# Graph layer kernel: row fetches by byte address, longer reads of row numbers, and a third tile shared by two queues

### Which function is being tuned?

```python
h = jnp.maximum(_layernorm(x, axis=-1), 0.0)
node_t = h @ W_node + b_node                 # one row of 256 per node
edge_t = edge_attr_128 @ W_edge + b_edge     # one row of 256 per edge
messages = node_t[src] * edge_t
aggregated = segment_sum(messages, dst, num_segments=6250)
out = x + aggregated @ W_out + b_out
```

### Which lines change?

A table of row numbers, 320 to a block, is multiplied by 1024 on the chip during the first stage, and a row is then fetched by its byte offset into the table seen as bytes, where before it was fetched by its row number. SyncE reads 28 offsets at a time and ScalarE 19, where both read 8. The two fetched tiles of a block are now tiles 22 and 23, one pair, multiplied by one VectorE instruction. Tile 1 of every second block, from block 2 on, is fetched too, a half in each of the two blocks before its use: 40 rows a block by SyncE, 24 by ScalarE. GpSimd gathers 60 tiles in odd blocks and 59 in even ones. The last full pair of output tiles is finished inside the last stretch, the last edge tiles have semaphores of their own, and the zeroing of `aggT` and the adding of the output bias move.

```diff
-    ZP, ZD, ZA = 2048, 5120, 2048
+    ROW = 4 * D
+    SPLOAD, ACTLOAD = 28, 19
+    SPN, ACTN = P + 40, P + 24
+    ZD, ZA, ZB = 4096, 2048, 2560
...
+        table_bytes = node_table.bitcast(U8).rearrange("n d -> (n d)")
+        row_at = nc.dram_tensor("row_at", (NBLK + 2, SPN + ACTN), I32, kind="Internal").ap()
...
+        pair_rows = sb("pair_rows", [P, 2, D])
+        row_pair = [x_ring[:, 1, 1:3, :], pair_rows[:]]
+        third_rows = x_ring[:, 0, 2, :]
+        row_calc = pair_rows[0:NBLK + 2, :, :].rearrange("p t d -> p (t d)").bitcast(I32)[:, 0:SPN + ACTN]
+        sp_idx = [x_ring[0:1, 2, 2 + z, :].bitcast(I32)[:, 0:SPN] for z in range(2)]
+        act_idx = [x_ring[0:1, 1 - z, 3, :].bitcast(I32)[:, 0:ACTN] for z in range(2)]
...
+        def row_in_table(byte):
+            return table_bytes[bass.ds(byte, ROW)].rearrange("(a n) -> a n", a=1)
...
+                if v == 11:
+                    sp.dma_start(row_calc, src_rows).then_inc(rows_listed, 16)
...
+                if v == 21:
+                    sp.wait_ge(rows_scaled, 1)
+                    sp.dma_start(row_at, row_calc).then_inc(row_at_stored, 16)
...
 
-            def load_hand_indices(b, z):
-                sp.dma_start(hand_idx[:, z, :], src_hand[bass.ds(b, 1), :]).then_inc(hand_idx_loaded[z], 16)
-
-            def fetch_rows(z, first, rows=16):
-                for p in range(first, first + rows, 8):
-                    _, at = nc.values_load_multi_w_load_instructions(
-                        hand_idx[0:1, z, p:p + 8], engines=[nc.sync.engine], min_val=0, max_val=N - 1,
-                        skip_runtime_bounds_check_because="src holds row numbers of x")
-                    for k in range(8):
-                        sp.dma_start(hand[p + k:p + k + 1, z, :], node_table[bass.ds(at[k], 1), :]
-                                     ).then_inc(hand_landed[z], 16)
+            def load_sp_indices(b, z):
+                sp.dma_start(sp_idx[z], row_at[bass.ds(b, 1), 0:SPN]).then_inc(sp_idx_loaded[z], 16)
+
+            held = [None]
+
+            def fetch_rows(z, first, rows=SPN // 8):
+                for n in range(first, first + rows):
+                    if n % SPLOAD == 0:
+                        held[0] = nc.values_load_multi_w_load_instructions(
+                            sp_idx[z][0:1, n:n + SPLOAD], engines=[nc.sync.engine], min_val=0, max_val=(N - 1) * ROW,
+                            skip_runtime_bounds_check_because="src holds row numbers of x")[1]
+                    if n < P:
+                        sp.dma_start(row_pair[z][n:n + 1, 0, :].bitcast(U8), row_in_table(held[0][n % SPLOAD])
+                                     ).then_inc(sp_landed[z], 16)
+                    else:
+                        q = n - P + (0 if z else 64)
+                        sp.dma_start(third_rows[q:q + 1, :].bitcast(U8), row_in_table(held[0][n % SPLOAD])
+                                     ).then_inc(sp_third, 16)
...
-                    sp.wait_ge(msg_ready, 32 * b - 1)
-                sp.wait_ge(hand_idx_loaded[1 - z], 16 * turns)
+                    sp.wait_ge(msg_ready, 32 * b - 20)
+                sp.wait_ge(sp_idx_loaded[1 - z], 16 * turns)
                 if not (static and b in (0, NBLK - 1)):
-                    load_hand_indices(b + 2, z)
+                    load_sp_indices(b + 2, z)
                 for c in range(4):
...
                             sp.dma_start(x_res, rows_of(x, 2 * b - 4, 2)).then_inc(x_res_loaded, 16)
+                        if (c, s) == (2, 0) and z == 0 and not (static and b == 0):
+                            sp.wait_ge(msg_ready, 32 * b + 1)
+                            sp.sem_inc(third_free, 1)
                         if not (static and b == NBLK - 1):
-                            fetch_rows(1 - z, 32 * c + 16 * s)
-            load_hand_indices(1, 1)
-            load_hand_indices(2, 0)
+                            fetch_rows(1 - z, (2 * c + s) * (SPN // 8))
...
+                        continue
                     pool.indirect_dma_start(out=gathered[:, s, j, :], out_offset=None, in_=node_table,
...
                 for c in range(4):
                     pool.wait_ge(idx_staged, 4 * b + c + 1)
...
-                    gather(b, c, 1, 8 if c < 3 else 6 if isinstance(b, int) and b == 0 else 5)
+                    gather(b, c, 0, 6 if c == 1 and not (isinstance(b, int) and b == 0) else 8, c == 0 and third)
+                    gather(b, c, 1, 6 if c == 3 else 8)
             gather_block(0, False)
-            with pool.Fori(1, NBLK) as b:
-                gather_block(b, True)
+            gather_block(1, False)
+            with pool.Fori(1, NBLK // 2) as q:
+                gather_block(2 * q, True)
+                gather_block(2 * q + 1, False)
+            gather_block(NBLK - 1, True)
             pool.wait_ge(idx_staged, IT)
             gather(NBLK, 0, 0)
-            gather(NBLK, 0, 1, 4)
+            pool.wait_ge(msg_ready, 32 * NBLK - 2)
+            pool.sem_inc(gather_turn, 1)
+            for t in range(4):
+                pool.indirect_dma_start(out=gathered[:, 1, t, :], out_offset=None, in_=node_table,
+                                        in_offset=bass.IndirectOffsetOnAxis(ap=src_stage[:, 0, 8 + t:9 + t], axis=0)
+                                        ).then_inc(tail_landed[t], 16)
...
             def fetch_rows(z, first, rows):
                 for n in range(first, first + rows):
-                    if n % 8 == 0:
+                    if n % ACTLOAD == 0:
                         held[0] = nc.values_load_multi_w_load_instructions(
-                            act_idx[0:1, z, n:n + 8], engines=[nc.scalar.engine], min_val=0, max_val=N - 1,
+                            act_idx[z][0:1, n:n + ACTLOAD], engines=[nc.scalar.engine], min_val=0, max_val=(N - 1) * ROW,
                             skip_runtime_bounds_check_because="src holds row numbers of x")[1]
-                    act.dma_start(act_rows[z][n:n + 1, :], node_table[bass.ds(held[0][n % 8], 1), :]
-                                  ).then_inc(act_landed[z], 16)
+                    if n < P:
+                        act.dma_start(row_pair[z][n:n + 1, 1, :].bitcast(U8), row_in_table(held[0][n % ACTLOAD])
+                                      ).then_inc(act_landed[z], 16)
+                    else:
+                        q = n - P + 40 + (0 if z else 64)
+                        act.dma_start(third_rows[q:q + 1, :].bitcast(U8), row_in_table(held[0][n % ACTLOAD])
+                                      ).then_inc(act_third, 16)
 
             def seed_block(b, z, turns):
...
                         if (c, j) == (0, 1):
                             raw_roots(b)
...
+                if v == 17:
+                    dve.wait_ge(rows_listed, 16)
+                    nc.vector.tensor_scalar(row_calc, row_calc, float(ROW), None, ALU.mult).then_inc(rows_scaled, 1)
...
+                if (c, u, r) == (1, 1, 1) and turn:
+                    z, turns = turn
+                    dve.wait_ge(sp_landed[z], 16 * P * turns)
+                    dve.wait_ge(act_landed[z], 16 * P * turns)
+                    rows = row_pair[z]
...
-                if (c, u, r) == (3, 3, 0) and hand_turn:
-                    z, turns = hand_turn
+                if (c, u, r) == (0, 0, 0) and third_turn is not None:
                     nc.vector.tensor_tensor(msg[:, q, 0, :], ps_E[q][:, 0, :], gathered[:, s, 2 * q, :], ALU.mult)
-                    dve.wait_ge(hand_landed[z], 16 * P * turns)
-                    nc.vector.tensor_tensor(msg[:, q, 1, :], ps_E[q][:, 1, :], hand[:, z, :], ALU.mult).then_inc(msg_ready, 1)
-                elif (c, u, r) == (1, 1, 1) and hand_turn:
-                    z, turns = hand_turn
-                    nc.vector.tensor_tensor(msg[:, q, 0, :], ps_E[q][:, 0, :], gathered[:, s, 2 * q, :], ALU.mult)
-                    dve.wait_ge(act_landed[z], 16 * P * turns)
-                    nc.vector.tensor_tensor(msg[:, q, 1, :], ps_E[q][:, 1, :], act_rows[z], ALU.mult).then_inc(msg_ready, 1)
+                    dve.wait_ge(sp_third, 16 * 80 * third_turn)
+                    dve.wait_ge(act_third, 16 * 48 * third_turn)
+                    nc.vector.tensor_tensor(msg[:, q, 1, :], ps_E[q][:, 1, :], third_rows, ALU.mult).then_inc(msg_ready, 1)
...
+            def add_x(total, ready):
+                sums = ps_B[:].rearrange("p (t d) -> p t d", t=2)
+                nc.vector.tensor_tensor(sums, sums, bias2[:, 2, :, :], ALU.add).then_inc(out_biased, 1)
+                dve.wait_ge(out_biased, total)
+                nc.vector.tensor_tensor(out_sb[:], sums, x_res, ALU.add).then_inc(ready, 1)
...
+            def last_half(t):
+                dve.wait_ge(tail_landed[t], 16)
+                nc.vector.tensor_tensor(msg[:, 1, t % 2, :], ps_E[1][:, t % 2, :], gathered[:, 1, t, :], ALU.mult
+                                        ).then_inc(tail_msg, 1)
+
+            def last_quad():
```

(178 more changed lines are left out.)

41 lines of the change are left out of this document (15 added, 26 removed).

### What did one profiled run look like?

One profiled execution on the slowest core, in us unless ns is written; L12 is line 12 of the kernel. 1 busy time (PEld: TensorE's weight loads), 2 busy tenths in 40 slices (PEclk: granted clock), 3 DMA queues, 4 the chain that ended last, 5 costly groups with the idle time before them and its releaser, 6 DMA issues.

```text
span 2008.6 us, 55198 instructions
## 1 busy us (share of the span) xinstructions
PE 1727.0 (86%) x10471; PEld 1572.1 (78%) x10471; DVE 931.4 (46%) x2155; ACT 583.2 (29%) x1027; POOL 1488.7 (74%) x1574
## 2 busy tenths in 40 slices
PE   8789898898898888898888898898888888888997
PEld 6678787787787888787887887787887787877886
DVE  6354444444444444444444454444444444544543
ACT  6522232222222232232232222222222222222231
POOL 7677777777777777777777777777777777777774
PEclk9899899998998998898998999998998998999998
DMA  9755555555555555555555555555555555555553
GB/s 301 250 156 172 156 172 172 173 169 171 172 160 182 173 157 174 172 170 173 173 166 173 168 175 172 167 175 173 167 171 172 163 167 170 164 173 173 165 186 115
DMA packets 138045, 349.09 MB, mean 174 GB/s; under 512 B 36196, under 2 KB 56960, under 8 KB 137728
## 3 DMA queue, kind: packets, MB, share of 16 engines
q0 software_dynamic: 75072, 205.10, 34.9%
q1 hardware_dynamic: 50206, 132.09, 19.8%
q10 hardware_dynamic: 12450, 9.20, 1.5%
HBM read 333.42 MB, written 12.82 MB: 172 GB/s over the span
## 4 chain that ended last, share of the span: by engine, by line
SPq 25%; PE 22%; issue 18%; ACTq 14%; DMA 8%; POOL 5%; DVE 3%; ACT 3%; DVEq 1%; POOLq 0%
SPq L291 17%; ACTq L478 12%; PE ps_E L899 10%; PE ps_A L913 10%; SPq L287 5%; POOL gathered L366 5%; DMA e_sb<-in_edge 4%; ACT ps_E L438 3%; DMA gathered<-node_table,src_stage 2%; DVE msg L690 2%; SPq L279 2%; DMA x_ring<-in_x 1%; ACTq L475 1%; PE ps_B L940 1%; PE ps_E L873 1%
## 5 line engine op out<-in xcount | busy, mean ns | idle before, releaser
L366 POOL DMA_INDIRECT gathered<-node_table,src_stage x1514 | 1437.8, 950 | 486.2 <-issue 413.7
L899 PE MATMUL ps_E<-we_sb,e_sb 128*128 128x256 f32 x3224 | 933.1, 415 | 175.1 <-DMA e_sb<-in_edge 163.2
L913 PEld LDWEIGHTS ps_A<-sel,msg 128*128 128x128 f32 x6448 | 905.9, 204 | 153.1 <-DVE msg L690 63.3
L913 PE MATMUL ps_A<-sel,msg 128*128 128x80 f32 x6448 | 877.9, 282 | 88.2 <-DVE msg L690 88.0
L438 ACT COPY ps_E<-bias 128x512 f32<-128x512 f32 x802 | 472.4, 589 | 1242.4 <-issue 629.6
L899 PEld LDWEIGHTS ps_E<-we_sb,e_sb 128*128 128x128 f32 x3224 | 593.8, 204 | 244.4 <-issue 112.4
L690 DVE TENSOR_TENSOR msg<-ps_E,gathered 128x512 f32<-128x512 f32 x733 | 500.9, 683 | 236.5 <-DMA gathered<-node_table,src_stage 120.0
L699 DVE TENSOR_TENSOR aggT<-aggT,ps_A 128x160 f32 x403 | 129.6, 322 | 604.9 <-PE ps_A L913 581.8
L650 DVE TENSOR_TENSOR sel<-ps_I,rel 128x320 f32<-128x320 f32 x403 | 193.9, 481 | 42.2 <-issue 37.9
L703 DVE COPY src_stage<-src_all 128x16 int32 (+1 forms) x100 | 18.7, 187 | 153.7 <-ACT aT_sb L460 153.7
L353 POOL DMA_INDIRECT raw<-in_x,src_early x50 | 47.4, 949 | 15.1 <-issue 15.1
(11 more groups left out here) (72 smaller groups left out, 289.2 us busy)
## 6 DMA issues: line engine op xcount, KB each, us to landing
e_sb<-in_edge SPq DMA_DIRECT2D x202, 512.0 KB
hand<-node_table SPq DMA_DIRECT2D x3072, 1.0 KB
act_hand<-node_table ACTq DMA_DIRECT2D x1536, 1.0 KB
x_ring<-node_table ACTq DMA_DIRECT2D x1536, 1.0 KB
gathered<-node_table,src_stage POOLq DMA_INDIRECT x1514
x_ring<-in_x SPq DMA_DIRECT2D x12, 512.0 KB, 6.6
node_table<-msg SPq DMA_DIRECT2D x24, 256.0 KB, 5.3
x_ring<-in_x SPq DMA_DIRECT2D x23, 256.0 KB
```

The source lines that it names most:

```text
L366: pool.indirect_dma_start(out=gathered[:, s, j, :], out_offset=None, in_=node_table, in_offset=bass.IndirectOffsetOnAxis(ap=src_stage[:, c ...
L899: last = nc.tensor.matmul(ps_E[j % 4][0:TE, t, :], e_sb[:, (j // 4) % 2, c * TE:(c + 1) * TE], we_sb[:], start=False, stop=True, skip_grou ...
L913: last = nc.tensor.matmul(ps_A[u % 2][:, h, 0:WIN], msg[0:TE, j % 4, t, h * P:(h + 1) * P], sel[0:TE, u % 2, 2 * r + t, :], start=(r == 0 ...
```

### What were the times without the change?

| quantity | value |
|---|---|
| time, median of 3 | 2013.31 us (2010.94 to 2013.69) |
| the profiled execution's own time | 2010.38 us |
| its span in the trace | 2008.6 us |
| busy share: TensorE, VectorE, ScalarE, GpSimd | 86%, 46%, 29%, 74% |
| granted TensorE clock, mean | 0.926 |
| chain that ended last: SyncE queue, ScalarE queue | 25%, 14% |
| chain that ended last: TensorE, GpSimd, "issue" | 22%, 5%, 18% |
| row fetches issued by SyncE, by ScalarE | 3072, 3072 |

### Did it help?

The edit cost 15.8% of the run time.

The changed kernel took 2331.84 us (median of 4, 2320.86 to 2336.09) against 2012.12 us before in the same comparison: a ratio of 1.158 (95% interval 1.154 to 1.163), 320 us slower. The profiled execution took 2336.09 us, its span is 2334.3 us.

A forecast was written before the change was run, and what follows sets the result against it. The prediction took GpSimd's gathers to set the pace, provided SyncE and ScalarE could bear the extra rows: 2013.3 us less 15 for 12 gathers and 6 at the end gave 1992 us, range 1976 to 2040.

The forecast's parts named there:

- GpSimd sets the pace with 1.254 us a gather, and 12 gathers fewer give 15 us: Edge stage: GpSimd issues 1,514 gathers with only some 20 us of stalls; taking 12 away at 1.254 us saves 15 us.
- A byte address drops the 37 ns register operation and its gap: SyncE's row fetches: FUSED_REGOPS and a gap of about 31 ns go, taking a step from 0.384 to 0.316 us.
- The rival: SyncE's fetches: the address operation stays, 84.5 us a block against about 76, 24 blocks end near 2215 us; slower given 0.23.
- A read of 28 takes SyncE 2.1 us: SyncE's offset reads: 2.1 us for 28 numbers, 2.65 with the delay beside it, six of them 16 us.
- ScalarE comes out about as full as before: ScalarE's queue in the edge stage: the extra rows leave it about as full as before; no sum given.
- SyncE at 73 us stays just under GpSimd's 74.6: SyncE's queue per block: 168 x 0.316 + 16 + 4 = 73 us, just under GpSimd's 59.5 x 1.254 = 74.6.
- The end of the kernel shortens by 6 us: After the last gather: half-size last products and an earlier output take about 6 us of the 18.8 left.

### Why was the prediction wrong?

The main cause of the measured 320 us: ScalarE's reads of 19 offsets follow each other 76 bytes apart, and six of eight begin off a multiple of 16 bytes. Such a read took 4.27 us, an aligned one of the same length 1.87 us. With the groups laid out 80 bytes apart, and nothing else changed, the kernel took 2080.5 us instead of 2331.8, so 251 us are the alignment. The 66 us that were still missing to the kernel before go with the third tile: without it as well the kernel took 1985.5 us, 27 less than before.

- *GpSimd sets the pace with 1.254 us a gather, and 12 gathers fewer give 15 us.* The pace was right: without the third tile and with aligned reads, 1514 gathers ran nearly without a stall in 1895 us. But the 15 us never came. In each kernel that kept the third tile, another engine had become later than GpSimd.
- *A byte address drops the 37 ns register operation and its gap.* Right: it is gone from the trace, and a step fell from 0.384 to 0.32 us. The rival, in which it stays and SyncE ends near 2215 us, did not happen; the time was lost elsewhere.
- *A read of 28 takes SyncE 2.1 us.* Nearly: 1.9 us. All of SyncE's reads begin at multiples of 112 bytes, so of 16.
- *ScalarE comes out about as full as before.* This step failed, and it was the one that had no sum: the reads of 19 got no price of their own. A block's reads on ScalarE went from 16 x 0.74 = 11.8 us to 6 x 4.27 + 2 x 1.9 = 29.4 us, while 152 steps of 0.32 us cost what 128 of 0.384 did. That is 17 us more in a queue that was nearly full, as the timeline of the kernel before shows:

```profile
1042.66 1.61 ACTq L478 DMA_DIRECT2D act_hand<-node_table  x4
...
1046.92 1.62 ACTq L478 DMA_DIRECT2D act_hand<-node_table  x4
```

Eight fetches with their read and the bank fillings among them took 4.26 us here, so sixteen such groups took 68 of a block's 77 us, before ScalarE's other copies and issues. A block went from about 77 to 91 us in the traces.

- *SyncE at 73 us stays just under GpSimd's 74.6.* The sum held: 21 fetches took 6.75 us and a read among them 1.9 more, so eight such groups and six reads are 66 us, and 70 with the 4 us of other issues. But it says nothing of how late the loads of edge features come, which SyncE issues between the fetches, and the margin was too fine even with ScalarE mended. With aligned reads the third tile cost twice. Its rows were issued last in the block before their use and VectorE waited 108 us for them; putting them first gained 31 us (2049.3). Taking the third tile out gained another 64 (1985.5). Of those, 39 to 46 come back when SyncE's 40 rows a block alone are left out (2002.9): TensorE's wait for edge loads falls from 179 to 32 us. How that wait turns into time is not shown, as the kernel before had 163 us of it. For the remaining 17 to 23 the trace of that run points to ScalarE's 24 rows (TensorE's products wait 86 us and its weight loads, which overlap them, 104 us for banks that ScalarE fills, against 8 and 10 without a third tile); leaving them out alone was not tried.
- *The end of the kernel shortens by 6 us.* Mis-sized: 18.8 us after the last gather became 18.7 in the changed kernel and 15.3 without the third tile, so 3.5 at best.

The Trainium skill, in "Runtime: NRT & Kernel Launch", section "Instruction fetch mechanics", says of a TENSOR_LOAD that loads registers from HBM that it costs about 200 ns a register even in bulk. The reads here come from SBUF, and their traces come near that figure only off alignment: with the 305 ns that a read of one register took on VectorE, each of the 18 others in a read of 19 cost (4.27 - 0.305) / 18 = 0.22 us. With an aligned start it was (1.868 - 0.305) / 18 = 0.09 us in reads of 19 and (1.905 - 0.305) / 27 = 0.06 us in reads of 28, and for these the measurement decides.

Two things stay open: why an edge load needs some 6 to 12 us to reach TensorE in the chains of the two kernels with aligned reads in which SyncE issues 168 fetches a block, where 3.5 to 4.5 were seen before; and what the byte address is worth by itself, since no run put the row numbers back alone.

### What carries over to other kernels?

When a list is read into registers in pieces, let each piece begin at a multiple of 16 bytes, and look at the minimum beside the median of the reads: two levels in one group (1.85 and 4.27 us) mean that something differs from read to read. Do the sum for every queue that gets work, not for the fullest alone. When several queues are within a few per cent of the pace, try a faster fetch as slack first: here the changed kernel with aligned reads and without the third tile was 1.4% faster than before, which is the sum of all its other changes, and with the third tile it was 1.7 to 3.1% slower.

### What did the runs show of the hardware?

- A register read that begins off a multiple of 16 bytes costs about 0.22 us a register on ScalarE (19 in 4.27 us) and 0.23 on SyncE (8 in 1.92 us, where 8 aligned took 0.78); an offset of 8 bytes is as slow as one of 4 or 12.
- An aligned read of 19 on ScalarE (1.87 us) took as long as one of 28 on SyncE (1.90 us); why is not shown, as no other length between 8 and 28 was tried. So 19 bought little: ScalarE's reading was 15.0 us a block in reads of 19 and 15.7 in reads of 8.
- Edge loads that took 3.5 to 4.5 us from issue to use in the chain of the kernel before took 5.6 to 12 us when the queue that issues them carried 168 row fetches a block, 0.32 us apart, in place of 128.
